# Three low halves on another engine, and three ScalarE evictions in another order, in a fused decoder layer

### What does this kernel compute?

```python
x = x + attn(layernorm(x), Wq, Wk, Wv, Wg, Wd, Wo)        # 16 query heads, 4 key heads, causal, keys masked and biased by sigmoid(gate) * delta
x = x + cross(layernorm(x), ctx, Wq, Wk, Wv, Wo, gq, gk)  # rmsnorm of each head of q and k before the scores
x = x + moe(layernorm(x), router_w, gate_up, down, ...)   # 64 experts, the top 8 weighed, and a shared expert

q_flat, k_flat, v_flat = h @ Wq, h @ Wk, h @ Wv
bias = (sigmoid(q_flat @ Wg) * (v_flat @ Wd)).transpose(0, 2, 1)
scores = einsum("bngqd,bnkd->bngqk", q, k) * scale + bias[:, :, None, None, :]
o = einsum("bngqk,bnkd->bngqd", softmax(where(allowed, scores, neg)), v)
attn = o.transpose(0, 3, 1, 2, 4).reshape(b, s, H * HD) @ Wo
```

### What was edited?

`LOWS_DVE` gets three more halves: the second of the value chunk and the second of the first two output chunks. GpSimd's list loses them, and with them all that it did for these chunks; it also makes the low parts of the first two cross query chunks sooner. ScalarE makes the high part of cross query chunk 0 before `exp(2)` instead of after `exp(4)`, that of chunk 1 after `exp(4)` instead of after `exp(6)`, and evicts the second turned routing weights before `gate_up_high(3)` instead of after it. The `low` of VectorE runs through the halves of a chunk in the order of `LOWS_DVE`, so it makes both halves at the place where it made one.

```diff
-LOWS_DVE = [..., (("wv", 0), 0), (("wo", 0), 0), (("wo", 1), 0),
+LOWS_DVE = [..., (("wv", 0), 0), (("wv", 0), 1), (("wo", 0), 0), (("wo", 0), 1), (("wo", 1), 0), (("wo", 1), 1),
             (("cwk", 0), 0), (("cwk", 0), 1), (("ctx", 0), 0), (("ctx", 0), 1)]
# GpSimd
-                norm(0), norm(1), low("wq", 1), low("wq", 2), widen_gates(), low("wq", 3), low("wv", 0), low("wo", 0), low("wo", 1), low("wo", 2, [0])
+                norm(0), norm(1), low("wq", 1), low("wq", 2), widen_gates(), low("wq", 3), low("wo", 2, [0])
...
-                item_norm(1), normalise(3), normalise(4), item_norm(2), low("cwq", 0), normalise(5), norm(2), normalise(6), item_norm(3), low("cwq", 1), normalise(7), ...
+                item_norm(1), low("cwq", 0), normalise(3), normalise(4), item_norm(2), low("cwq", 1), normalise(5), norm(2), normalise(6), item_norm(3), normalise(7), ...
# ScalarE
-                exp(2), job("fold", 2), o_hi(0), squares(1), p_hi(1), ...
-                exp(4), high(("cwq", 0)), job("fold", 5), o_hi(2), p_hi(3), job("fold", 6), exp(5), o_hi(3), p_hi(4), turned(1), exp(6), high(("cwq", 1)), squares(3), turned(2), o_hi(4)
+                high(("cwq", 0)), exp(2), job("fold", 2), o_hi(0), squares(1), p_hi(1), ...
+                exp(4), high(("cwq", 1)), job("fold", 5), o_hi(2), p_hi(3), job("fold", 6), exp(5), o_hi(3), p_hi(4), turned(1), exp(6), squares(3), turned(2), o_hi(4)
...
-                ... silu_table(), silu(0), gate_up_high(3)
-                weights_out(1), table_out(), ...
+                ... silu_table(), silu(0), weights_out(1)
+                gate_up_high(3), table_out(), ...
```

More of the change, by code:

```diff
@@ L57 @@
 STAGED_BEFORE = [STAGE_OF[:c].count(STAGE_OF[c]) for c in range(len(CHUNKS))]
-LOWS_DVE = [(("wq", 0), 1), (("wq", 1), 0), (("wq", 2), 0), (("wq", 3), 0), (("wk", 0), 0), (("wk", 0), 1), (("wv", 0), 0), (("wo", 0), 0), (("wo", 1), 0),
+LOWS_DVE = [(("wq", 0), 1), (("wq", 1), 0), (("wq", 2), 0), (("wq", 3), 0), (("wk", 0), 0), (("wk", 0), 1), (("wv", 0), 0), (("wv", 0), 1), (("wo", 0), 0), (("wo", 0), 1), (("wo", 1), 0), (("wo", 1), 1),
             (("cwk", 0), 0), (("cwk", 0), 1), (("ctx", 0), 0), (("ctx", 0), 1)]
@@ L524, in _ @@
                 pool.wait_ge(sem["consts_set"], 1)
-                norm(0), norm(1), low("wq", 1), low("wq", 2), widen_gates(), low("wq", 3), low("wv", 0), low("wo", 0), low("wo", 1), low("wo", 2, [0])
+                norm(0), norm(1), low("wq", 1), low("wq", 2), widen_gates(), low("wq", 3), low("wo", 2, [0])
                 context_split(), low("wo", 2, [1]), low("wo", 3), key_gain(), normalise(0), low("cwk", 1), item_norm(0), normalise(1), normalise(2)
-                item_norm(1), normalise(3), normalise(4), item_norm(2), low("cwq", 0), normalise(5), norm(2), normalise(6), item_norm(3), low("cwq", 1), normalise(7), item_norm(4), item_norm(5), low("cwq", 2)
+                item_norm(1), low("cwq", 0), normalise(3), normalise(4), item_norm(2), low("cwq", 1), normalise(5), norm(2), normalise(6), item_norm(3), normalise(7), item_norm(4), item_norm(5), low("cwq", 2)
                 item_norm(6), low("cwq", 3), item_norm(7), norm(3), item_norm(8), normalise(8), item_norm(9), normalise(9), item_norm(10)
@@ L663, in _ @@
                 job("v", 0), job("v", 1), exp(0), job("fold", 0), exp(1), squares(0), job("fold", 1), p_hi(0)
-                exp(2), job("fold", 2), o_hi(0), squares(1), p_hi(1), job("fold", 3), exp(3), o_hi(1), turned(0), p_hi(2), squares(2), job("fold", 4)
-                exp(4), high(("cwq", 0)), job("fold", 5), o_hi(2), p_hi(3), job("fold", 6), exp(5), o_hi(3), p_hi(4), turned(1), exp(6), high(("cwq", 1)), squares(3), turned(2), o_hi(4)
+                high(("cwq", 0)), exp(2), job("fold", 2), o_hi(0), squares(1), p_hi(1), job("fold", 3), exp(3), o_hi(1), turned(0), p_hi(2), squares(2), job("fold", 4)
+                exp(4), high(("cwq", 1)), job("fold", 5), o_hi(2), p_hi(3), job("fold", 6), exp(5), o_hi(3), p_hi(4), turned(1), exp(6), squares(3), turned(2), o_hi(4)
                 p_hi(5), job("fold", 7), exp(7), job("rows2", 0), p_hi(6), squares(4), o_hi(5), high(("cwq", 2)), squares(5), o_hi(6), turned(3)
@@ L671, in _ @@
                 turned(15), p_hi(13), o_hi(12), p_hi(14), exp(15), o_hi(13), p_hi(15), o_hi(14), p_hi(16), o_hi(15), route_exp(0)
-                o_hi(16), job("rows3", 0), gate_up_high(2), down_high(1), weights_out(0), job("rows3", 1), route_exp(1), silu_table(), silu(0), gate_up_high(3)
-                weights_out(1), table_out(), down_high(2), down_high(3), silu(1), silu(2), gate_up_high(4), inner_high(0)
+                o_hi(16), job("rows3", 0), gate_up_high(2), down_high(1), weights_out(0), job("rows3", 1), route_exp(1), silu_table(), silu(0), weights_out(1)
+                gate_up_high(3), table_out(), down_high(2), down_high(3), silu(1), silu(2), gate_up_high(4), inner_high(0)
                 for i in range(LAG, DUOS - 1):
```

### What did one profiled run look like?

The page is one execution under the profiler, slowest core; times in us unless marked ns, Lnnn a source line. Parts: engine busy times, 40 slices in busy tenths (PEclk is TensorE's granted clock), DMA queues, the critical chain, the costliest instruction groups (busy, mean ns, idle before and its releaser), DMA issues.

```text
span 201.6 us, 4075 instructions; the slowest of 8 cores (199.6 to 201.6 us)
## 1 busy us (share of the span) xinstructions
PE 193.2 (96%) x1450; PEld 179.2 (89%) x1450; DVE 148.7 (74%) x277; ACT 132.9 (66%) x312; POOL 106.9 (53%) x103
## 2 busy tenths in 40 slices
PE   7779999999998999999999999989999999999994
PEld 7578799999896888788899999989999999999993
DVE  2533779999988775878777877878786678888661
ACT  2368786889889756699699744586574666655530
POOL 3155747843287496564744323559655556777200
PEclk9999999999999999999999999999999999999999
DMA  5999996743300000610000099426999999610001
GB/s 134 242 325 334 339 333 189 218 163 118 137 2 0 3 0 0 252 78 0 0 0 3 9 278 325 174 68 171 237 335 373 272 215 287 147 47 10 2 3 52
DMA packets 11077, 29.61 MB, mean 147 GB/s; under 512 B 1264, under 2 KB 5424, under 8 KB 11056
## 3 DMA queue, kind: packets, MB, share of 16 engines
q1 hardware_dynamic: 10912, 29.21, 47.5%
q10 hardware_dynamic: 144, 0.13, 0.2%
HBM read 29.01 MB, written 0.33 MB: 146 GB/s over the span
## 4 chain that ended last, share of the span: by engine, by line
PE 84%; DMA 4%; DVE 4%; ACT 4%; issue 1%; SPq 1%; ACTq 0%; DVEq 0%
PE bank L119 21%; PE bank L121 20%; PE bank L120 20%; PE bank L1103 7%; DMA s_stage<-attn 4%; PE bank L1187 3%; PE bank L1117 3%; PE bank L1077 3%; PE bank L1039 1%; PE bank L1241 1%; ACT s_probs L581 1%; ACT L654 1%; DVE s_xn L710 1%; PE bank L978 1%; PE bank L1261 1%
## 5 line engine op out<-in xcount | busy, mean ns | idle before, releaser
L483 POOL TENSOR_TENSOR s_probs<-s_probs,s_rinv 128x512 f32<-128x512 f32 (+1 forms) x17 | 16.8, 990 | 20.2 <-DVE s_rinv L766 20.1
L489 POOL TENSOR_TENSOR s_item_rstd<-s_sums,s_neghalf 128x4 f32<-128x4 f32 x16 | 16.1, 1011 | 12.3 <-DVE s_sums L794 12.1
L644 ACT ACTIVATE s_silu<-bank 128x512 f32<-128x512 f32 x16 | 9.4, 596 | 19.1 <-PE bank L121 19.1
L119 PE MATMUL bank<-s_wdnH,s_innerL 128*128 128x256 f32 x64 | 18.2, 285 | 0.0
L120 PE MATMUL bank<-s_wdnL,s_innerH 128*128 128x256 f32 x64 | 18.1, 283 | 0.0
L121 PE MATMUL bank<-s_wdnH,s_innerH 128*128 128x256 f32 x64 | 18.1, 283 | 0.0
L848 DVE TENSOR_TENSOR s_act<-bank,s_silu 128x512 f32<-128x512 f32 x16 | 11.0, 688 | 9.2 <-PE bank L121 9.2
L860 DVE TENSOR_TENSOR bank<-s_act,s_shares 128x512 f32<-128x512 f32 x13 | 16.6, 1280 | 0.0
L495 POOL TENSOR_TENSOR s_wgu3L<-s_raw,s_wgu3H 128x512 fp32r<-128x512 f32 x8 | 11.1, 1409 | 7.8 <-ACT s_wgu3H L615 7.8
L841 DVE TENSOR_TENSOR s_wdnL<-s_raw,s_wdnH 128x512 fp32r<-128x512 f32 x16 | 13.7, 854 | 1.1 <-ACT s_wdnH L622 1.1
L495 POOL TENSOR_TENSOR s_wgu2L<-s_raw,s_wgu2H 128x512 fp32r<-128x512 f32 x8 | 11.0, 1401 | 4.5 <-ACT s_wgu2H L615 4.5
(11 more groups left out here) (252 smaller groups left out, 754.3 us busy)
## 6 DMA issues: line engine op xcount, KB each, us to landing
s_raw<-experts SPq DMA_DIRECT2D x16, 768.0 KB, 12.2
s_stage<-attn SPq DMA_DIRECT2D x16, 512.0 KB, 9.4
s_stage<-fold SPq DMA_DIRECT2D x8, 384.0 KB, 4.0
s_shares<-weight_table SPq DMA_DIRECT2D x8, 384.0 KB, 9.7
s_stage<-attn SPq DMA_DIRECT2D x2, 256.0 KB, 5.3
s_stage<-ctx SPq DMA_DIRECT2D x1, 256.0 KB, 8.0
s_raw<-shared SPq DMA_DIRECT2D x1, 256.0 KB, 10.4
s_shares<-weight_table SPq DMA_DIRECT2D x2, 128.0 KB, 3.0
```

The source lines that it names most:

```text
L119: nc.tensor.matmul(out, ll, rh, start=start, stop=False, skip_group_check=True)
L483: nc.gpsimd.tensor_tensor(probs, probs, unit_slot("rinv", u)[:, heads_of(i)].unsqueeze(2).to_broadcast(list(probs.shape)), ALU.mult).then_ ...
L489: nc.gpsimd.tensor_tensor(item_slot("item_rstd", r), item_slot("sums", r), s["neghalf"][:], ALU.pow).then_inc(sem["item_rstd_ready"], 1)
```

### What were the times without the change?

| what | value |
|---|---|
| time, median of 3 runs | 203.71 us (203.24 to 204.16) |
| the profiled execution's time, and its span on the slowest core | 203.37 us, 201.6 us |
| span of the other cores | 199.6 to 201.0 us |
| TensorE (PE) busy | 193.2 us, 96% |
| VectorE (DVE) busy | 148.7 us, 74% |
| ScalarE (ACT) busy | 132.9 us, 66% |
| GpSimd (POOL) busy | 106.9 us, 53% |
| granted TensorE clock | 1.0 of full speed on all cores |

### What was expected?

TensorE was taken to bound the kernel, busy 193.2 of 201.6 us. Minus 1.5, minus 0.6, plus 0.7, plus 0.3 made minus 1.1 us, so 202.6 us, range 201.7 to 203.8.

### What happened to the run time?

New time over old: 0.9945, so faster.

| what | before | after |
|---|---|---|
| time, median of 20 runs each | 203.46 us | 202.12 us |
| ratio | 1 | 0.9945, 95% interval 0.9929 to 0.9960 |
| the profiled execution's time, and its span | 203.37 us, 201.6 us | 202.33 us, 200.6 us |

The ratio makes the change 1.1 us faster (203.46 x 0.0055). The comparisons leave runs out in which one die had a lower granted TensorE clock; the two profiles of before and after have it at 1.0 of full speed, to within 0.002, on every core.

A forecast was written before the change was run, and what follows sets the result against it.

The forecast's parts named there:

- the waits shown: TensorE's short waits in reach: 0.7 us on a key eviction, 0.4 on the last folded weights, 0.6 on turned routing weights.
- Rows turned 1.5 us sooner: Turned normalised rows start about 1.5 us sooner, at 64.6 instead of 66.17 us; key eviction about 0.95 us sooner.
- The overlap of the rows with GpSimd's low part of the same chunk goes too: GpSimd's low part from 64.08 us no longer overlaps VectorE's normalised rows, which take 1.29 us against about 0.5 elsewhere.
- 0.6 us from the turned weights: At the turned routing weights, swapping them ahead of ScalarE's 1.05 us high part removes TensorE's 0.6 us wait.
- 0.7 us lost at 40 us: At 39.6 us the first cross query chunk delays the exponentials by 1.05 us; TensorE waits about 0.7 us.
- 0.3 us for late masks: GpSimd's remaining half still overlaps VectorE's last pair, so the mask chain may come late, counted at 0.3 us.
- The value pair no longer stretched: VectorE's 1.77 us operation, stretched by GpSimd's partner half, becomes two of about 0.65 us.
- The later stages pass it on: The later stages, nearly all matmul, pass on the summed gain of 1.1 us.
- The way to the other side: Delays at 26 and 39.6 us add up in VectorE's queue, cost 2.5 us, giving 204.1 us; slower had chance 0.07.

### Why was the prediction right, and what in it was off?

**Main cause.** The change is 1.1 us faster (ratio 0.9945, 0.9929 to 0.9960) because ScalarE no longer makes the 1.05 us high part of cross query chunk 1 just ahead of a key eviction that TensorE waits for. That takes 1.48 us out between TensorE's scores of unit 7 and its turn of the normalised rows: 9.49 us before, 8.01 after. With the two chunks' high and low parts put back and the rest of the change kept, the part took 9.48 us again and the ratio was 0.9974 (0.9936 to 1.0012); with the chunks' order alone changed it took 8.01 us and the ratio was 0.9942 (0.9908 to 0.9977). These two kernels ran on a chip whose TensorE clock fell to 0.81 of full speed around 45 us, where the loss told below did not show. So their ratios cannot be held against 0.9945, and the evidence is the stretch, which ran at full clock in both. The earlier turned weights add 0.74 us. Against both stand 0.82 us for the early high part of chunk 0 and 0.31 us for late masks. The later stages change by +0.16 and -0.21 us.

**The forecast of -1.1 us held; one cause in it did not.** It was 202.6 us with a range of 201.7 to 203.8; the medians are 202.12 and, for before, 203.46 us. The stretches of TensorE's timeline add up to -1.22 us. The premise that only the waits shown could be won was too narrow: the two at 60 us are 0.69 and 0.41 us, and TensorE's starts came 1.48 us sooner.

- *Rows turned 1.5 us sooner.* Measured: -1.48 us in the part from unit 7's scores, -1.56 us in the whole stretch. The key eviction came 0.96 us sooner against those scores (5.16 us before, 4.20 after), where 0.95 was forecast. Of the 1.48 us, 0.85 lie ahead of the fold that waited for that eviction (1.29 us after the probability turn before it, then 0.44) and 0.58 at the turned rows (1.01 us after the last probability turn, then 0.43), where VectorE had made the normalised rows in 0.41 instead of 1.29 us.
- *The overlap of the rows with GpSimd's low part of the same chunk goes too.* It went, but the prediction gave it a place of its own beside ScalarE's move, as if the low part had to move for it, and that failed. With the low part put back late on GpSimd, and ScalarE's high part left early, the rows still took 0.41 us and were done 0.34 us before the low part began. ScalarE's move alone does both.
- *0.6 us from the turned weights.* Measured: -0.74 us from the turned weights to the shares, and another -0.21 us up to the last matmul. The forecast counted the matmul's wait of 0.6 us; the time between the two starts was 1.60 us before and is 0.86 us after. The other 0.21 us do not come from the chunks' order: with that alone changed the last stretch took 66.42 or 66.43 us at full clock, as before, and with the chunks put back and the rest kept 66.19 to 66.21 us. No run parts the earlier weights from the three halves, so that they come from the weights, right ahead of them, is likely and not shown.
- *0.7 us lost at 40 us.* Measured: +0.82 us from the first scores to the third turn. ScalarE's 1.06 us operation at 39.66 us puts off the exponentials and the fold's eviction; VectorE waits 0.74 us for that at 42 us, and the first output product moves from 13.50 to 14.38 us after the first scores. With chunk 0 back behind the fifth exponentials and only chunk 1 sooner, the stretch took 16.16 to 16.30 us, as before (16.21), also where the masks were late; the ratio was 0.9904 (0.9848 to 0.9960), which takes in 0.9945, so the time alone does not yet show that kernel to be the better one.
- *0.3 us for late masks.* Measured: +0.31 us in the mean, but 0 on one core, 0.1 on another and 0.4 on six. It is the overlap foreseen: GpSimd's half begins at 25.08 us and VectorE's pair at 25.15, and the pair takes 2.37 us. On the core without loss, core 7, VectorE began at 23.56 us and GpSimd at 24.30: VectorE's pair took 1.28 us and GpSimd's half 1.69 instead of 1.29. With GpSimd's half put behind the context halves the pair took 1.28 us on all cores, and gate products to spread masks 7.07 us where the clock was full.
- *The value pair no longer stretched.* VectorE's 1.77 us operation became a pair of 1.29 us, as forecast, but the traces show no time won by it: VectorE's work there ends in a wait for TensorE either way, 1.20 us before and 1.60 us after.
- *The later stages pass it on.* They did, but for 0.2 us that the prediction had at nothing: between VectorE's addition at 110 us and the statistics of the rows it takes 0.90 us instead of 0.53, and from the second to the third turn of normalised rows it took 32.07 to 32.11 us on the eight cores instead of 31.85 to 31.88. The pause is 0.88 to 0.90 us on every core of every kernel with the three halves and 0.52 or 0.53 on every core of the two without them. The earlier turned weights come some 20 us later than it, so it goes with the halves; how they bring it about is open.
- *The way to the other side,* the delays at 26 and 40 us adding up in VectorE's queue to 2.5 us, did not come. They sum to 1.13 us (0.31 + 0.82), as much as on their own: the loss at 40 us is about 0.8 us on the two cores where the masks came 0 and 0.1 us late too (16.97 and 16.96 us).

So the three halves are a losing part of the change, as far as the traces show: no stretch of TensorE before the routing weights got shorter by them, 0.31 us was lost at the masks and 0.2 us at 111 us. No kernel with all of the change but the halves was run, so their price in the kernel's time is not measured. Whether they help the first loads cannot be told, since the gate products start anywhere from 20.8 to 23.0 us in either kernel.

### What carries over to other kernels?

In a list that an engine works through in order, a long operation that nobody waits for belongs where that engine waits anyway. A high part of 1.05 us cost 0.8 us ahead of the exponentials, 1.5 us ahead of the key eviction, and nothing where ScalarE had waited 0.96 us for TensorE. Count a shift of work by where it falls against the other engine, not by its length: a GpSimd half that began 0.07 us ahead of VectorE's pair, and one that began 0.18 us behind it, both made a pair of 1.28 us one of 2.37, and one that began 0.74 us behind it, in the second half of the pair, cost the pair nothing. And where TensorE's order is unchanged, compare its starts stretch by stretch: they agree to a few hundredths on all cores, while the spans of the eight cores differ by 2.0 and 2.7 us.

### What did the runs show of the hardware?

A low part on GpSimd, which reads two tensors from SBUF, does not run side by side with a low part or with the normalised rows on VectorE, which read and write SBUF: whoever begins first runs at its own speed, and the other is longer by about what was left. VectorE's pair took 1.28 us alone and 2.37 with GpSimd's 1.29 us half begun 0.07 us ahead. In the kernel with only chunk 1 sooner GpSimd began 0.18 us after the pair, waited for the pair's first half and took 1.63 us, and the pair's second half then waited in turn (2.37 us again). VectorE's operations that read a bank were not stretched: evictions during GpSimd's low parts stayed at 0.68 us. Nor did GpSimd's item norm, of 128 x 4 elements, stretch the normalised rows: in the changed kernel they took 0.41 us, from 64.08 to 64.49 us, while it is shown from 63.85 to 64.87 us. The Trainium skill, page "SBUF — State Buffer", section "SBUF: two separate sides", says that the two engines share one port pair as an exclusive lock, held for a whole instruction, and that a VectorE operation with two SBUF inputs takes part in it against a GpSimd operation that reads SBUF. The traces of the low parts agree with that, with the lock passed on between the two operations of a pair. The item norm reads SBUF too and held up nothing that the low part beside the same rows did hold up (0.41 against 1.29 us), so by the trace it did not hold the ports for the whole of the 1.02 us shown; there the measurement decides.

TensorE's granted clock was 1.0 of full speed (2.4 GHz) almost throughout in four profiles, two of them of the changed kernel, and 0.81 for tens of microseconds in the others. What brings it down does not show: with the chunks back in their old order TensorE was busy without a break from 26 to 34 us on core 4 and then fell to 0.81, and in the kernel before it was busy for 12.00 of the 12 us from 34 to 46 us and stayed at 1.0. At 0.81 the waits for ScalarE and VectorE vanish: one kernel had it from 20 to 100 us on every core, and TensorE was busy for 79.96 of these 80 us. The change's loss at 40 us showed only at full clock. So what an order of operations is worth has to be read at the clock at which it will run.
